# Layer 0 maximum pass as b + relu(a - b) in four bank pairs

### What is the reference?

```python
q = (query @ Wq + bq).reshape(B, Nq, H, D).transpose(0, 2, 1, 3)
k = (key_value @ Wk + bk).reshape(B, Nkv, H, D).transpose(0, 2, 1, 3)
v = (key_value @ Wv + bv).reshape(B, Nkv, H, D).transpose(0, 2, 1, 3)
attn = jnp.einsum('bhqd,bhkd->bhqk', q, k) * scale
attn = jnp.clip(attn, -CLAMP, CLAMP)
attn = jax.nn.softmax(attn, axis=-1)
x = jnp.einsum('bhqk,bhkd->bqhd', attn, v).reshape(B, Nq, Cq)
```

### What was edited?

Chunks are taken in pairs: b is the even chunk, a the odd one. For each pair the keys of b and the differences of the keys of a and b are kept; the scores of a head from the differences ("above") and from the keys of b ("base") go to two bank pairs, four pairs in turn. ScalarE writes relu of the first to SBUF, VectorE adds the second and takes the maximum over the columns in one instruction. GpSimd's queue loads the context into the fp32r tile, rounded by the transfer, and all projections use 128 rows, with rows 64 to 127 of the second part zero. Key blocks are evacuated 896 columns at a time. The mask is summarized on VectorE, by a maximum per pair of chunks, and the merge of a pair's maxima comes during the next pair.

```diff
+UNITS = 2 * H
+SLOTS = 4
+
+
+def pair_order(extra):
+
+    order = []
+    for h in range(H):
+        order += [("above", h), ("base", h)] + extra.get(h, [])
+    return order
+
+
+FULL = pair_order({2: [("keys", 0)], 5: [("keys", 1)], 8: [("diff", 0)], 11: [("diff", 1)]})
+LAST = pair_order({1: [("key0", 0)], 4: [("key0", 1)], 7: [("value0", 0)], 9: [("value0", 1)],
+                   11: [("value0", 2)], 13: [("value0", 3)]})
+
+
+def unit_bank(order, kind, i):
+
+    return 2 * (order.index((kind, i)) % 4)
...
-        kn = ks[:, k0_at + HQ:].rearrange("p (b t n) -> p b t n", b=2, t=2)
+        kn = [ks[:, k0_at + HQ:].rearrange("p (e t n) -> p e t n", e=2, t=2),
+              ks[:, 0:4 * CH].rearrange("p (e t n) -> p e t n", e=2, t=2)]
...
-        acc = pr_flat[:, 0:4 * CH].bitcast(BF16).rearrange("p (j n) -> p j n", j=8)
-        stage = [oacc_flat[:, 0:CH // 2].bitcast(BF16),
-                 pr_flat[:, 4 * CH:4 * CH + CH // 2].bitcast(BF16)]
+        stage = pr_flat[:, 0:SLOTS * CH].rearrange("p (i k n) -> p i k n", i=SLOTS, k=2)
...
-            nc.gpsimd.memset(acc, -3.0e38).then_inc(S["acc_init"], 1)
+            def load_max0(c):
+                if c >= 2:
+                    pool.wait_ge(S["m0_proj"], 2 * c + 2)
+                pool.dma_start(ct[:, c % 2, X_AH, :], ctx_t[0:P, c * CH:(c + 1) * CH]).then_inc(S[f"m0_ct{c % 2}"], 16)
+                pool.dma_start(ct[0:64, c % 2, X_B, :], ctx_t[P:CKV, c * CH:(c + 1) * CH]).then_inc(S[f"m0_ct{c % 2}"], 16)
+
+            load_max0(0)
+            load_max0(1)
             pool.wait_ge(S["expo"], 3)
+            nc.gpsimd.memset(ct[64:P, :, X_B, :].bitcast(F32), 0.0).then_inc(S["ct_zero"], 1)
...
-            nc.gpsimd.memset(ks[96:P, 0:k0_at - 8 * T].bitcast(F32), 1.0).then_inc(S["ks_ones"], 1)
+            nc.gpsimd.memset(ks[96:P, 4 * CH:k0_at - 8 * T].bitcast(F32), 1.0).then_inc(S["ks_ones"], 1)
...
+            pool.wait_ge(S["m0_head"], UNITS * NSUP)
+            nc.gpsimd.memset(ks[96:P, 0:4 * CH].bitcast(F32), 1.0).then_inc(S["ks_ones"], 1)
...
-            def split_max0(c, b):
-                act.wait_ge(S["m0_raw"], 32 * (c + 1))
-                act.wait_ge(S["m0_proj"], 4 * c + 4)
-                nc.scalar.copy(ct[:, b, X_AH, :], raw[:, 0, :])
-                nc.scalar.copy(ct[0:64, b, X_B, :], raw[0:64, 1, :]).then_inc(S["m0_split"], 1)
-
-            def key_block_max0(c, b, i):
-                t, n = i // 2, i % 2
-                if i == 0:
-                    act.wait_ge(S["m0_head"], H * c + H)
-                act.wait_ge(S["m0_proj"], 4 * c + i + 9)
-                nc.scalar.activation(kn[:, b, t, n * NB:(n + 1) * NB], ps[:, 4 + i % 2, 0:NB], ACT.Identity,
-                                     bias=bk0[:, t:t + 1]).then_inc(S["m0_keys"], 1)
+            def base_keys(s, t):
+
+                if t == 0:
+                    act.wait_ge(S["m0_head"], UNITS * s)
+                act.wait_ge(S["m0_proj"], 4 * s + t + 5)
+                at = unit_bank(FULL, "keys", t) if s > 0 else 4 + 2 * t
+                nc.scalar.activation(kn[s % 2][:, 0, t, :].rearrange("p (k n) -> p k n", k=2), ps[:, at:at + 2, 0:NB],
+                                     ACT.Identity, bias=bk0[:, t:t + 1]).then_inc(S["m0_keys"], 1)
...
-            def mask_sum(s):
-
-                if s == 0:
-                    act.wait_ge(S["ld_mask"], 16)
-                    act.wait_ge(S["qp"], 1)
-                else:
-                    act.wait_ge(S["mask_sum"], s)
-                nc.scalar.activation(scrap[:, 0:2 * CH], mflat[:, 2 * CH * s:2 * CH * (s + 1)],
-                                     ACT.Copy, accum_out=cnt[:, s:s + 1]).then_inc(S["mask_sum"], 1)
...
-                for j in range(8):
-                    at = head_bank(b, 2 * j + 1)
-                    act.wait_ge(S["m0_head"], H * c + 2 * j + 34)
-                    act.wait_ge(S["m0_acc"], 8 * c + j + 1)
-                    nc.scalar.copy(stage[j % 2].rearrange("p (k n) -> p k n", k=2), ps[:, at:at + 2, 0:NB]
-                                   ).then_inc(S["m0_staged"], 1)
-                    if nxt and j in (1, 3, 4, 6):
-                        key_block_max0(c + 1, 1 - b, (1, 3, 4, 6).index(j))
-                    if split and j == 2:
-                        split_max0(c + 2, b)
-                    if j == 5:
-                        for s in sums:
-                            mask_sum(s)
...
+            def above_base(s, h):
+
+                at = unit_bank(FULL if s < NSUP - 1 else LAST, "above", h)
+                act.wait_ge(S["m0_head"], UNITS * s + 2 * h + 1 + UNITS)
+                act.wait_ge(S["m0_red"], H * s + h - SLOTS + 1 + H)
+                nc.scalar.activation(stage[:, h % SLOTS], ps[:, at:at + 2, 0:NB], ACT.Relu
+                                     ).then_inc(S["m0_staged"], 1)
+
+            for t in range(2):
+                base_keys(0, t)
+            for s in range(NSUP - 1):
+                for h in range(H):
+                    above_base(s, h)
+                    if h in (2, 5):
+                        base_keys(s + 1, (2, 5).index(h))
+                    if h == 8 and s == NSUP - 2:
+                        act.wait_ge(S["m0_proj"], 4 * (NSUP - 1) + 6)
+                        split_hi0(0, 0)
+                if s == 4:
+                    act.wait_ge(S["ld_ffw"], 32)
+                    for k in range(2):
+                        nc.scalar.activation(scrap, ffw[:, 2048 * k:2048 * k + 2048], ACT.Abs,
+                                             accum_out=wsum[:, k:k + 1]).then_inc(S["wsum"], 1)
+                        act.wait_ge(S["wsum"], k + 1)
...
-            def reduce_head(c, b, h, bank=None):
-
-                bank = head_bank(b, h) if bank is None else bank
-                dve.wait_ge(S["m0_head"], H * c + h + 33)
-                V.tensor_reduce(cm_e[:, h // 2:h // 2 + 1, b], ps[:, bank:bank + 2, 0:NB], AX_XY, ALU.max
-                                ).then_inc(S["m0_red"], 1)
-
-            def accumulate_head(c, j):
-
-                dve.wait_ge(S["m0_staged"], 8 * c + j + 9)
-                V.tensor_tensor(acc[:, j], acc[:, j], stage[j % 2], ALU.max).then_inc(S["m0_acc"], 1)
-
-            def merge_max0(c, b):
-                dve.wait_ge(S["m0_red"], 8 * c + 16)
-                V.tensor_tensor(mx_e[:, :, 0], mx_e[:, :, 0], cm_e[:, :, b], ALU.max
-                                ).then_inc(S["m0_merge"], 1)
-
-            def chunk_max0(c, b, merge=True):
-                dve.wait_ge(S["m0_merge"], c + 1)
-                for j in range(8):
-                    reduce_head(c, b, 2 * j)
-                    if j == 1 and merge:
-                        merge_max0(c - 1, 1 - b)
-                    if j > 0:
-                        accumulate_head(c, j - 1)
-                accumulate_head(c, 7)
-
-            dve.wait_ge(S["acc_init"], 1)
-            chunk_max0(0, 0, merge=False)
-            chunk_max0(1, 1)
-            with dve.Fori(2, NCH - 2, 2) as c:
-                for b in range(2):
-                    chunk_max0(c + b, b)
-            chunk_max0(NCH - 2, 0)
+
+            def key_differences(s, t, buf, at):
+
+                dve.wait_ge(S["m0_head"], UNITS * s)
+                dve.wait_ge(S["m0_keys"], 2 * s + t + 1)
+                dve.wait_ge(S["m0_proj"], 4 * s + t + 7)
+                V.scalar_tensor_tensor(kn[buf][:, 1, t, :].rearrange("p (k n) -> p k n", k=2), ps[:, at:at + 2, 0:NB],
+                                       bk0[:, t:t + 1],
+                                       kn[buf][:, 0, t, :].rearrange("p (k n) -> p k n", k=2).bitcast(F32),
+                                       ALU.add, ALU.subtract).then_inc(S["m0_diff"], 1)
+
+            def head_max(s, buf, h, order=FULL):
+
+                at = unit_bank(order, "base", h)
+                dve.wait_ge(S["m0_head"], UNITS * s + 2 * h + 2 + UNITS)
+                dve.wait_ge(S["m0_staged"], H * s + h + 1 + H)
+                V.memset(pause2[:, h % 2:h % 2 + 1], 0.0)
+                nc.vector.tensor_tensor_reduce(
+                    out=stage[:, h % SLOTS], in0=ps[:, at:at + 2, 0:NB], in1=stage[:, h % SLOTS],
+                    scale=1.0, scalar=-3.0e38, op0=ALU.add, op1=ALU.max,
+                    accum_out=cm2[:, buf, h:h + 1]).then_inc(S["m0_red"], 1)
+
+            def merge_max0(s, buf):
+
+                dve.wait_ge(S["m0_red"], H * s + 2 * H)
+                V.tensor_tensor(mx[:, :], mx[:, :], cm2[:, buf, :], ALU.max).then_inc(S["m0_merge"], 1)
+
+            def any_kept(s):
+
+                if s == 0:
+                    dve.wait_ge(S["ld_mask"], 16)
+                V.tensor_reduce(cnt[:, s:s + 1], mflat4[:, CH // 2 * s:CH // 2 * (s + 1)], AX_X, ALU.max
+                                ).then_inc(S["mask_any"], 1)
+
+            def pair_max0(s, buf, first=False):
+                dve.wait_ge(S["m0_merge"], s + 1)
+                for h in range(H):
+                    head_max(s, buf, h)
```

(224 more changed lines are left out.)

45 lines of the change are left out of this document (5 added, 40 removed).

### What does the profiler show before the change?

The page is one execution under the profiler, slowest core; times in us unless marked ns, Lnnn a source line. Parts: engine busy times, 40 slices in busy tenths (PEclk is TensorE's granted clock), DMA queues, the critical chain, the costliest instruction groups (busy, mean ns, idle before and its releaser), DMA issues.

```text
span 1142.9 us, 21211 instructions
## 1 busy us (share of the span) xinstructions
PE 944.5 (83%) x7651; PEld 699.5 (61%) x7651; DVE 645.1 (56%) x936; ACT 537.1 (47%) x626; POOL 173.4 (15%) x93
## 2 busy tenths in 40 slices
PE   3878888758999999999988758885999989999414
PEld 2545555536777777777756546554887868887303
DVE  5778999872111122222252144994878767778592
ACT  2787888627666666666645512100333323333011
POOL 4000000131111111111175022133003030000000
PEclk9988999779999999999998769998999999999765
DMA  7213121154565665555634332112001000000000
GB/s 211 74 42 122 48 71 57 32 129 87 130 140 130 144 145 128 128 128 128 143 82 98 112 102 56 29 50 55 1 1 38 1 6 1 1 1 1 1 0 5
DMA packets 37319, 81.73 MB, mean 72 GB/s; under 512 B 9553, under 2 KB 17426, under 8 KB 37138
## 3 DMA queue, kind: packets, MB, share of 16 engines
q1 hardware_dynamic: 37266, 81.01, 28.5%
HBM read 41.54 MB, written 0.13 MB: 36 GB/s over the span
## 4 chain that ended last, share of the span: by engine, by line
PE 44%; issue 20%; DVE 11%; SPq 9%; ACT 8%; DMA 6%; POOL 1%; DVEq 1%; ACTq 0%; POOLq 0%
PE ps L1498 9%; SPq L310 8%; DMA ks<-khl 6%; PE ps L1291 5%; PE ps L1508 5%; PE ps L1519 4%; PE ps L1303 4%; PE ps L1245 4%; PE ps L1273 4%; PE ps L1500 2%; DVE cm L813 1%; ACT pr L555 1%; ACT oacc L555 1%; PE ps L1282 1%; ACT khl L592 1%
## 5 line engine op out<-in xcount | busy, mean ns | idle before, releaser
L617 ACT ACTIVATE pr<-ps 128x1024 f32<-128x1024 f32 x196 | 199.9, 1026 | 131.6 <-DVEq L966 128.2
L1291 PE MATMUL ps<-qs,ks 128*128 128x256 f32 x784 | 146.4, 309 | 23.2 <-DMA ks<-khl 14.6
L1245 PE MATMUL ps<-ks 128*128 128x448 f32 x448 | 135.2, 424 | 32.3 <-ACT pr L555 13.5
L1291 PEld LDWEIGHTS ps<-qs,ks 128*128 128x128 f32 x784 | 106.0, 190 | 66.3 <-issue 38.1
L1498 PE MATMUL ps<-ks,ct 128*128 128x512 f32 x448 | 126.1, 404 | 6.9 <-issue 4.2
L813 DVE TENSOR_REDUCE cm<-ps 128x1 f32<-128x896 f32 x112 | 120.7, 1085 | 16.1 <-PE ps L1245 14.7
L1245 PEld LDWEIGHTS ps<-ks 128*128 128x128 f32 x448 | 80.8, 206 | 75.4 <-DVE cm L813 25.1
L1303 PE MATMUL ps<-pr,v 128*17 128x128 f32 x3136 | 125.3, 278 | 0.2 <-ACT pr L617 0.2
L847 DVE SCALAR_TENSOR_TENSOR khl<-ps,bk,khl 128x448 fp32r<-128x448 f32 x56 | 38.2, 683 | 151.5 <-ACT khl L592 151.5
L695 ACT ACTIVATE pr<-ps 128x1024 f32<-128x1024 f32 x56 | 57.6, 1029 | 110.5 <-DVE ps L1096 109.7
L405 POOL TENSOR_TENSOR ct<-raw,ct 128x896 fp32r<-128x896 f32 x14 | 30.6, 2188 | 498.5 <-ACT ct L537 498.5
(11 more groups left out here) (260 smaller groups left out, 1307.4 us busy)
## 6 DMA issues: line engine op xcount, KB each, us to landing
ks<-khl SPq DMA_DIRECT2D x168, 224.0 KB, 4.8
raw<-in_ctxT SPq DMA_DIRECT2D x36, 448.0 KB, 3.8
raw<-in_ctxT SPq DMA_DIRECT2D x54, 224.0 KB, 4.3
ffw<-in_mask_q SPq DMA_DIRECT2D x1, 1568.0 KB, 9.3
ffw<-in_W1T SPq DMA_DIRECT2D x1, 1024.0 KB, 4.9
ffw<-in_W2T SPq DMA_DIRECT2D x1, 1024.0 KB, 7.3
pr<-in_Wq SPq DMA_DIRECT2D x1, 1024.0 KB, 5.0
pr<-in_Wkt SPq DMA_DIRECT2D x1, 1024.0 KB, 7.3
```

Of the source, the lines that this page charges most:

```text
L617: nc.scalar.activation(pr[:, (HALVES * b + u) % 4, :], bank(2 * (u % 2), 2), ACT.Exp).then_inc(S["e0_exp"], 1)
L1245: last = mm(ps[:, bank + n, 0:NB], qn[:, h, :], kn[:, b, t, n * NB:(n + 1) * NB], start=True, stop=True)
L1291: last = mm(ps[:, 2 * z + k // 2, (k % 2) * 256:(k % 2) * 256 + 256], ks_v[:, b, gg, t * P:(t + 1) * P], qs[:, gg * 256:gg * 256 + 256], s ...
```

### How fast was the old version?

| what | us |
|---|---|
| time, median of 3 runs (lowest, highest) | 1148.38 (1146.78, 1153.75) |
| time of the profiled execution | 1144.78 |
| its span in the profile | 1142.9 |
| PE, DVE, ACT, POOL busy in the span | 944.5, 645.1, 537.1, 173.4 |
| first score matmul of the layer 0 maximum pass, from the span's start | 28.08 |
| first instruction of the accumulator's fold | 242.63 |
| 28 to 80: PE, DVE, ACT busy; granted clock | 40.26, 38.20, 43.04; 0.93 |
| 118 to 181: PE, DVE, ACT busy; granted clock | 55.38, 62.52, 52.94; 1.00 |
| 181 to 225: PE, DVE, ACT busy; granted clock | 35.12, 38.55, 32.98; 0.84 |

### What happened to the run time?

Faster: a run takes 4.3% less time than it did.

The kernel after takes 1098.66 us (median; 1097.61 to 1101.33), against 1148.24 us before in the same job: a ratio of 0.9566, 95% interval 0.9534 to 0.9597, 49.6 us less. The profiled execution has a span of 1095.8 us against 1142.9 us.

A forecast was written before the change was run, and what follows sets the result against it. VectorE was taken to bound the layer 0 maximum pass. Pass 30 us, fold and reduce 8, earlier start 3, less 2 for GpSimd's later fill, sum to 39 us less: 1109 us, range 1092 to 1128.

The forecast's parts named there:

- VectorE sets the pace before: Layer 0 maximum pass of the kernel before: VectorE sets the pace, 12.61 us a chunk, 25.2 us for two.
- the hand-over behind it: Behind the layer 0 maximum pass: the 7.31 us fold and its 1.09 us final reduce go, 8 us; 2 us may return.
- 23.6 us a pair: Layer 0 maximum pass after the change, pair at full flow: 21.1 us of VectorE work plus 2.5 us waits, against 25.2 us.
- 1.17 us for a head's fused maximum: VectorE's fused add-and-maximum per head, from 64 starts in 73.9 us of layer 1's maximum pass; 18.8 us for 16 heads.
- 2.5 us of waits: Per pair in the layer 0 pass: extra units shift the four bank pairs, so some relu inputs wait for an earlier maximum.
- The whole pass: Layer 0 maximum pass: 142 us for 6 pairs, last 25, mask maxima 3.5, weight sums 3, lower clock 10: 184 against 214 us.
- The last pair, with keys and values: End of the layer 0 maximum pass: the last pair, with keys and values, takes 25 us.
- the general 30 us: Layer 0 maximum pass: 30 us less, 184 against 214 us, including that ScalarE's mask sums no longer stall the first chunks.
- TensorE has room: Layer 0 maximum pass: TensorE, at about 0.19 us a matmul, has room beside VectorE, which sets the pace.
- the start 3 us earlier: Start of the layer 0 maximum pass: GpSimd's shorter fills should bring it about 3 us earlier.
- GpSimd's later fill: A fill that GpSimd does later after the change; it may return 2 us of the gain.
- The rival, TensorE at the lower clock level: Lower clock throughout: 80 matmuls a pair make 30 us, bank waits 4 more; kernel about 1161 us; slower by over 1%: 0.03.

### Why was the prediction right, and where it was off?

**Main cause.** Three parts of like size, 16 to 17 us each, make up the 49.6 us. Taken one after the other: with the mask summarized on VectorE and no longer on ScalarE, the kernel before went from 1148.8 to 1132.7 us. With the new form on top (relu of the difference on ScalarE, one fused add-and-maximum on VectorE, four bank pairs, the load rounded by the transfer, key blocks of 896 columns, no fold), but the second projection still on 64 rows, it took 1115.8 us. With all projections on 128 rows it took 1098.7 us. The new form costs VectorE about 19 us of work per pair of chunks where the old one kept it busy for all of 25.2 us, but the pair came down only to 24.2 us with 64 rows and to 21.9 us with 128. Full height needs the new form: given to the old one it took a pair of chunks from 25.2 to 25.0 us and left the kernel at 1132.4 us against 1132.7 us. The new form alone, with the mask sums left on ScalarE and 64 rows, took 1129.1 us, 19.4 us less than before, of which the fold at the end of the pass is 8.4 us by its rows. The mask is worth less in the new form: its sums put back alone on ScalarE in the kernel after cost 9.4 us. Which part of the new form shortens the pair isn't shown. ScalarE was relieved in it too, from 52.9 us of work in 63 us, an estimated 21.2 us for two chunks, to 16.4 us a pair, so the fused maximum need not be all of it.

**Right: VectorE sets the pace before, and the change takes work from it.** The prediction forecast 1109 us and said that a pair would fall below the 25.2 us of two chunks. It did, to 21.9 us, and the time was 1098.7 us. That 1109 us is only 10 us off is partly luck: the pass gained 45 us and not 30 us, the hand-over behind it 4.5 us and not 6 us, the start nothing and not 3 us, and 2.7 us were lost later, for which no term stood. With 0.28 us a head added on VectorE the pair went to 24.7 us, so its work still counts after the change.

**The term that was mis-sized: 23.6 us a pair; it measured 21.9 us.** It was built from 1.17 us for a head's fused maximum, read off layer 1's pass, and 2.5 us of waits. The instruction lasts the same 1087 ns here, but two of them start 1.02 us apart when nothing is waited for. Layer 1's starts are 1.02 and 1.25 us apart in turn (712.37, 713.62, 714.64, 715.90 us), with a short stop at every second head. There are two bank pairs there: TensorE's loads stood 29.6 us for the maxima to free them, and the scores for the maximum of 713.62 us ended at 713.58 us. The mean of 1.17 us holds these stops and the merges between chunks. So 16 heads cost 16.3 us, not 18.8 us. The waits were rather larger than said, about 3 us of 22, and in another place: the prediction put them to relu inputs behind shifted bank pairs, and 2.6 us of them stand behind the two projections of base keys. A pitch read off a stage with other buffers holds that stage's waits.

**The whole pass: 184 us forecast, 168 us measured, against 213 us before.** Without mask maxima, weight sums and slow clock the first six pairs were to take 142 us, with them 158 us; they took 141 us, of which 131 us are six pairs at full flow. The last pair, with keys and values, took 26.8 us where 25 us had been forecast. The stalls by ScalarE's mask sums were put into the general 30 us without a price; they alone were 9 to 16 us.

**The step that failed: "TensorE has room".** The prediction took TensorE off the path because its matmuls fill less than the pair. On average that holds; but bank pairs come free one by one. Four times in a pair of chunks TensorE puts a projection between a freed bank pair and the scores that ScalarE and VectorE need next. With the second projection on 64 rows each of these took 1.67 us and not 0.82 us; VectorE's two longest stops in a pair grew from 1.2 and 1.4 us to 1.8 and 2.0 us, and the kernel was 17 us slower. The prediction gave full height no term at all.

**Missed: the start 3 us earlier.** The layer norm's last step did end earlier (9.97 us against 14.47 us), with GpSimd's fill 3.51 us long and not 6.49 us. But ScalarE then started on the weights at 13.38 us, against 8.14 us before, after a transfer that had not landed, and the first maximum came at 29.48 us against 29.34 us. GpSimd's queue now moves context at that time; that this delayed the weights is argued, not shown.

**Right in its size, wrong in its place: what the hand-over gives back.** The fold and its reduce went, 8.45 us between the last merge and the next step, and 3.5 us came back, where 2 us had been forecast for GpSimd's later fill. That fill ran from 168.64 to 171.73 us, where the last pair begins, and nothing waited for it. What came back are two small VectorE steps that now meet GpSimd's rounding of a chunk. The fold had met it too, and its 7.31 us were in part a wait for GpSimd; the last section has the rows.

**The rival, TensorE at the lower clock level, didn't come.** The granted clock is 1.00 in the pairs up to 124 us, 0.90 and 0.97 in the two stretches behind it, and 1.00 again in the last. By the prediction's own terms (24 us more in the pass, 8 and 3 us less for fold and start, 2 us back) this rival would make 1163 us, not 1161 us.

### What carries over to other kernels?

Take the time of an instruction from the profile, but not its pitch from another stage: start-to-start times hold that stage's waits. An engine whose busy share leaves room can still be on the path, where a buffer freed by the slowest engine passes through it; follow one buffer round its cycle before a term is set to zero. A part that buys nothing in the old form can be worth as much as any other in the new one, so undo parts in the new kernel as well as trying them in the old.

### What did the runs show of the hardware?

**A 64-row matmul between 128-row ones costs more than a full one.** Line 1226 of the kernel before, 64 rows, durations in ns as min/median/max:

```profile
L1226 PEld LDWEIGHTS ps<-ct,wk x56: 182/183/285, 23.4 to 212.4; 64*128 64x128 f32 x56
L1226 PE MATMUL ps<-ct,wk x56: 462/468/739, 23.4 to 212.4; 64*128 64x448 f32 x56
```

and line 1233 of the kernel after, the same product on 128 rows:

```profile
L1233 PEld LDWEIGHTS ps<-ct,wk x56: 187/188/338, 22.1 to 163.4; 128*128 128x128 f32 x56
L1233 PE MATMUL ps<-ct,wk x56: 358/367/578, 22.5 to 163.6; 128*128 128x448 f32 x56
```

The weight loads take the same. By the Trainium skill, "TensorE: Matmul & The Clock Gate", section "LDWEIGHTS (loading the stationary operand)", the time of a load goes by its columns and not by its rows; the trace agrees (183 and 188 ns). But the matmul itself took 468 ns in place of 367 ns (medians), and around the 64-row load the engine stood 0.2 to 0.3 us each time the row count changed, where with equal rows loads follow 0.20 us apart. Rows of zeros made the projection twice as fast: its four matmuls took 0.82 us in the kernel after, and 1.67 us in the same kernel with 64 rows.

**VectorE and GpSimd hold each other up, by the kind of operands.** In the kernel before, the timeline where GpSimd rounds a chunk:

```profile
215.51 2.07 POOL L405 TENSOR_TENSOR ct<-raw,ct 128x896 fp32r<-128x896 f32 x1 [201.20 <-ACT ct L537]
...
216.22 1.85 DVE L819 TENSOR_TENSOR pr<-pr,oacc 128x896 bf16<-128x896 bf16 x1
...
217.66 2.35 POOL L408 TENSOR_TENSOR ct<-raw,ct 64x896 fp32r<-64x896 f32 x1
217.99 2.50 DVE L819 TENSOR_TENSOR pr<-pr 128x896 bf16<-128x896 bf16 x1
```

The accumulation has two inputs in SBUF and takes 0.61 us elsewhere. Each of these two ends about 0.5 us behind the GpSimd step that it met. The fold of the kernel before (242.63 to 249.94 us, two SBUF inputs as well) met the next rounding:

```profile
243.28 3.30 POOL L405 TENSOR_TENSOR ct<-raw,ct 128x896 fp32r<-128x896 f32 x1 [23.27 <-ACT ct L537]
246.66 2.80 POOL L408 TENSOR_TENSOR ct<-raw,ct 64x896 fp32r<-64x896 f32 x1
```

Its 6272 columns would take 4.3 us at 0.61 us for 896 (an estimate), and it too ends about 0.5 us behind GpSimd's second step (249.46 us). So some 3 us of its 7.31 us were waiting, and GpSimd's two steps took 3.30 and 2.80 us where they take 2.1 us each beside the fused maxima. In the kernel after GpSimd works likewise from 160.36 to 164.69 us, and the fused maxima there, one input from PSUM, keep to 1.09 us. By the Trainium skill, "GPSIMD Engine Reference", section "1. Specifications", the engines contend where VectorE's instruction has two SBUF inputs or runs in a 2-port mode; the slowed accumulations and the fused maxima that kept their time agree. The new form thus also made these steps of the pass immune, and a part of the price stayed behind the pass (kernel after, VectorE's timeline):

```profile
197.84 1.95 DVE L872 CAST mhi<-mx 128x16 fp32r<-128x16 f32 x1
...
200.05 1.93 DVE L875 TENSOR_TENSOR ml<-mx,mhi 128x16 f32<-128x16 f32 x1
```

In the kernel before these two took 0.17 and 0.19 us. Here they end with GpSimd's two steps, at 199.8 and 202.0 us. The cast has a single input; that it runs in a 2-port mode isn't shown.
